# One program order for five engines laid out anew in a conv-scan mixer with a top-k expert layer

### Which function is being tuned?

```python
x = x + conv_ref(ln_c(x))            # per 32-channel quarter: 3x3 depthwise conv, SiLU, selective scan, norm, gate, 1x1; then norm, proj
t = to_tokens(x)                     # 2304 tokens of 128 channels per image
xn = ln_t(t)
affinity = softmax(xn @ gate)        # 16 experts
gating, index = top_k(affinity.T, 288)       # each expert takes its 288 best tokens
h = gelu(take(xn, index) @ w1 + b1)          # per expert 128 -> 128
ye = h @ w2 + b2
t = t + zeros.at[index].add(gating * ye)     # scatter-add of all experts into the tokens
```

### Which lines change?

The diff, cut to POOL's calls and to the turn of expert 1; the calls of the other engines are shuffled likewise:

```diff
--- before.py
+++ after.py
@@ -302,459 +302,459 @@
...
         gather(0)
         gather(1)
...
+    gather(2)
...
-    gather(3)
...
-    scatter(0)
...
-    gather(2)
...
-    scatter(1)
...
-    turn(1)
...
+    turn(1)
...
-    turned(1)
...
+    turned(1)
...
+    scatter(0)
     gather(4)
...
-    scatter(2)
...
+    gather(5)
...
+    scatter(1)
+    gather(3)
...
-    gather(5)
-    scatter(3)
...
-    gather(7)
...
+    scatter(2)
...
-    scatter_mixed(0)
...
-    gather(6)
...
+    gather(7)
...
+    scatter(3)
...
+    gather(6)
+    scatter_mixed(0)
...
-    scatter(4)
...
-    gather(8)
...
-    scatter(5)
...
-    gather(10)
...
-    scatter(6)
...
-    gather(9)
...
-    scatter(7)
...
-    gather(11)
...
-    scatter_mixed(1)
...
-    gather(13)
-    scatter(8)
...
-    gather(12)
...
+    gather(9)
+    scatter(4)
+    gather(8)
+    scatter(5)
...
+    gather(10)
+    scatter(6)
...
-    scatter(9)
...
-    gather(14)
...
-    scatter(10)
...
-    gather(15)
...
-    scatter(11)
...
-    scatter_mixed(2)
...
+    scatter(7)
+    gather(11)
+    scatter_mixed(1)
+    scatter(8)
+    gather(12)
+    scatter(9)
+    gather(13)
+    scatter(10)
+    gather(15)
+    scatter(11)
+    gather(14)
+    scatter_mixed(2)
     scatter(12)
...
     scatter(13)
     scatter(14)
     scatter(15)
...
+    gather(16)
...
-    gather(16)
-    scatter_mixed(3)
...
-    gather(17)
...
+    scatter_mixed(3)
+    gather(17)
...
```

More of the change, by code:

```diff
@@ L304, in step @@
         gather(1)
+    scale_mixed(0)
+    gather(2)
     q.lg_scale(s)
-    q.lg_shift(s)
+    fetch(1)
     q.lg_exp(s)
-    q.lg_norm(s)
-    gather(3)
+    f.load(nxt, other)
+    layer2(0)
     m.conv(s, 0, 0)
+    m.conv(s, 0, 1)
     m.conv(s, 0, 3)
-    m.conv(s, 0, 1)
     m.conv(s, 0, 2)
     m.conv(s, 0, 4)
-    m.conv(s, 0, 5)
-    layer2(0)
     ka = q.bank7()
     q.affinity_turn(s, ka)
[L319 to L322, removed]
+    m.conv(s, 0, 5)
+    q.lg_shift(s)
+    q.lg_norm(s)
     weigh(0)
-    scatter(0)
     q.begin_search(s)
@@ L327, in step @@
     q.ahead(s, 0)
-    m.conv(s, 1, 3)
+    m.conv(s, 1, 0)
     m.conv(s, 1, 1)
     total(0)
+    m.z(s, par, 0, 0)
+    turn_mixed(0)
     m.z(s, par, 0, 1)
[L332 to L336, removed]
     decide(0)
     q.count(s, 1, ka)
+    q.affinity_copy(s, ka)
+    turn(0)
+    m.conv(s, 1, 3)
     total(1)
+    m.pre(s, 0)
+    m.u(s, 0)
+    turned_mixed(0)
+    m.zs(s, 0)
     q.ahead(s, 1)
@@ L342, in step @@
     q.count(s, 2, ka)
[L343 to L350, removed]
-    gather(2)
[L352 to L355, removed]
-    scatter(1)
     m.conv(s, 1, 4)
-    m.conv(s, 1, 5)
     k1 = m.bank7()
     m.fc1(s, par, k1)
+    m.conv(s, 1, 2)
+    turned(0)
+    m.relu1(s, k1)
+    q.ahead(s, 2)
+    m.clamp(s, 0)
+    total(2)
+    m.conv(s, 1, 5)
     decide(2)
+    m.conv(s, 2, 0)
@@ L362, in step @@
+    m.conv(s, 2, 3)
+    layer2(1)
+    m.conv(s, 2, 1)
     q.count(s, 3, ka)
+    total(3)
     q.ahead(s, 3)
[L364 to L368, removed]
-    turn(1)
[L370 to L373, removed]
+    weigh(1)
     decide(3)
     q.count(s, 4, ka)
+    m.conv(s, 2, 2)
+    m.conv(s, 2, 4)
+    m.conv(s, 2, 5)
+    turn(1)
+    m.z(s, par, 1, 0)
+    tables()
+    m.soft(s, 0)
+    total(4)
     m.delta(s, 0)
-    total(4)
@@ L378, in step @@
-    m.z(s, par, 1, 1)
     q.ahead(s, 4)
-    turned(1)
-    turn(2)
     decide(4)
     q.count(s, 5, ka)
+    m.z(s, par, 1, 1)
+    m.z(s, par, 2, 0)
+    layer1(0)
+    turn(2)
+    m.u(s, 1)
+    m.z(s, par, 2, 1)
+    turned(1)
+    m.u(s, 2)
+    total(5)
+    layer2(2)
+    m.pre(s, 1)
+    m.du(s, 0)
     q.ahead(s, 5)
     m.zs(s, 1)
-    layer1(0)
+    layer2(3)
+    m.spread_b(s, 0)
+    decide(5)
+    weigh(2)
+    total(6)
     before(0)
     turned(2)
-    m.z(s, par, 2, 0)
-    m.du(s, 0)
@@ L391, in step @@
[L391 to L395, removed]
-    m.zs(s, 2)
[L397 to L401, removed]
+    layer1(1)
+    m.pre(s, 2)
+    q.count(s, 6, ka)
+    q.ahead(s, 6)
+    m.clamp(s, 1)
+    decide(6)
+    total(7)
+    turn(3)
+    m.dbu(s, 0)
+    q.count(s, 7, ka)
+    weigh(3)
+    rest(0)
+    q.normalise(s, 0)
+    m.zs(s, 2)
     tables()
+    m.decay(s, 0)
+    q.affinity_rows(s)
+    m.soft(s, 1)
@@ L403, in step @@
     before(1)
[L404 to L409, removed]
-    gather(4)
-    m.pre(s, 2)
-    scatter(2)
[L413 to L416, removed]
+    turned(3)
+    scatter(0)
+    gather(4)
+    gather(5)
+    m.clamp(s, 2)
+    q.ahead(s, 7)
+    scatter(1)
+    gather(3)
+    layer1(3)
+    turn_mixed(1)
     raw(0)
-    gather(5)
-    scatter(3)
-    turn_mixed(1)
+    before(3)
+    m.soft(s, 2)
     turned_mixed(1)
-    m.spread_b(s, 0)
@@ L423, in step @@
-    m.clamp(s, 2)
-    m.soft(s, 2)
-    q.ahead(s, 7)
+    layer1(2)
+    turn(4)
     decide(7)
     m.delta(s, 1)
[L428 to L431, removed]
-    gather(7)
[L433 to L439, removed]
     blend(0)
     m.spread_b(s, 1)
+    total(8)
+    m.spread_c(s, 0)
+    m.scan(s, 0)
+    q.count(s, 8, ka)
+    m.du(s, 1)
     q.ahead(s, 8)
+    m.delta(s, 2)
     decide(8)
+    before(2)
@@ L444, in step @@
+    scatter(2)
+    turned(4)
     gelu(0, 2)
-    m.du(s, 1)
+    summed(0)
+    m.dbu(s, 1)
     layer2(4)
-    m.scan(s, 0)
+    layer1(4)
+    turn(5)
+    m.spread_b(s, 2)
+    weigh(4)
     q.count(s, 9, ka)
-    summed(0)
-    scatter_mixed(0)
-    m.spread_c(s, 0)
-    weigh(4)
-    m.delta(s, 2)
-    total(9)
-    layer2(5)
-    m.spread_b(s, 2)
-    fetch(0)
-    gather(6)
+    layer2(5)
+    total(9)
+    m.spread_c(s, 1)
+    layer2(6)
+    q.normalise(s, 1)
+    before(4)
+    turned(5)
@@ L459, in step @@
+    q.ahead(s, 9)
+    m.du(s, 2)
+    weigh(5)
+    decide(9)
+    gather(7)
+    m.dbu(s, 2)
+    scatter(3)
     k2 = m.bank7()
     m.fc2(s, k2)
-    q.ahead(s, 9)
-    decide(9)
-    before(4)
+    rest(1)
+    m.spread_c(s, 2)
+    total(10)
+    turn(6)
+    q.normalise(s, 2)
     tables()
-    turn(5)
-    weigh(5)
-    turned(5)
+    m.decay(s, 1)
+    m.sex(s, k2)
+    raw(1)
     scale_mixed(1)
-    m.dbu(s, 1)
-    m.spread_c(s, 1)
-    layer2(6)
+    gather(6)
+    scatter_mixed(0)
@@ L472, in step @@
+    fetch(0)
+    weigh(6)
     q.count(s, 10, ka)
-    total(10)
     m.hc(s, 0)
[L475 to L480, removed]
     q.ahead(s, 10)
     decide(10)
-    m.dbu(s, 2)
-    m.decay(s, 1)
+    layer1(5)
+    turn(7)
     m.decay(s, 2)
[L486 to L489, removed]
+    turned(6)
     before(5)
[L491 to L494, removed]
-    scatter(4)
-    turn(7)
@@ L497, in step @@
-    turned(6)
     turned(7)
-    m.scan(s, 2)
     layer1(6)
@@ L502, in step @@
     blend(1)
+    layer1(7)
+    flip(0)
+    total(11)
+    m.yc(s, 0)
+    m.scan(s, 1)
+    q.count(s, 11, ka)
     summed(1)
-    layer1(7)
     before(7)
-    flip(0)
     flipped(0)
+    gelu(1, 7)
+    m.sq2(s, 0)
+    m.scan(s, 2)
+    tables()
+    m.rstd2(s, 0)
+    q.ahead(s, 11)
+    decide(11)
     m.hc(s, 1)
     m.hc(s, 2)
-    total(11)
-    fetch(1)
     layer2(7)
-    q.ahead(s, 11)
-    decide(11)
+    m.var2(s, 0)
+    total(12)
     q.count(s, 12, ka)
-    gather(8)
-    fetch(2)
+    m.yc(s, 1)
     m.se(s, k2)
     q.ahead(s, 12)
[L520 to L523, removed]
     decide(12)
     weigh(7)
+    turn_mixed(2)
+    flip(1)
+    total(13)
     q.count(s, 13, ka)
[L527 to L531, removed]
-    scatter(5)
+    turn(8)
+    m.var2(s, 1)
+    layer2(9)
+    total(14)
     m.yn(s, 0)
-    total(13)
     q.ahead(s, 13)
     decide(13)
-    flip(1)
-    gather(10)
-    turn(8)
+    q.count(s, 14, ka)
+    turned_mixed(2)
     m.sq2(s, 1)
-    m.var2(s, 1)
-    q.count(s, 14, ka)
-    scatter(6)
+    scale_mixed(2)
+    flipped(1)
+    turned(8)
+    m.yc(s, 2)
     m.g(s, 0)
-    flipped(1)
-    put(1)
     q.ahead(s, 14)
-    layer2(9)
-    total(14)
-    turned(8)
-    gather(9)
     decide(14)
-    m.yc(s, 2)
-    scatter(7)
-    q.normalise(s, 1)
     m.rstd2(s, 1)
-    gather(11)
+    m.sq2(s, 2)
     weigh(9)
     layer2(8)
-    scale_mixed(2)
     q.above(s)
@@ L563, in step @@
     q.cross(s, kc)
-    m.sq2(s, 2)
-    scatter_mixed(1)
+    m.yn(s, 1)
+    q.bases(s, kc)
+    weigh(8)
+    q.ranks(s)
     m.var2(s, 2)
[L567 to L580, removed]
     m.g(s, 1)
     q.places(s)
+    rest(2)
+    f.cen1(nxt, other, 0)
+    layer1(8)
+    turn(9)
+    f.cen1(nxt, other, 1)
@@ L583, in step @@
+    m.rstd2(s, 2)
+    raw(2)
+    f.sq1(nxt, 0)
+    turned(9)
+    before(8)
     kp = q.bank7()
     q.places_turn(s, kp)
-    f.sq1(nxt, 0)
+    turn(10)
+    f.var1(nxt, 0)
+    m.yn(s, 2)
+    f.sq1(nxt, 1)
     turned(10)
-    m.yn(s, 2)
-    f.var1(nxt, 0)
     f.rstd1(nxt, 0)
     q.digits(s, kp)
-    f.cen1(nxt, other, 1)
-    f.sq1(nxt, 1)
-    m.g(s, 2)
     kh0 = q.bank7()
     q.hot(s, 0, kh0)
-    gather(13)
-    scatter(8)
-    layer2(10)
     f.var1(nxt, 1)
     layer1(9)
-    q.hot_scale(s, 0, kh0)
```

(157 more changed lines are left out.)

### What does the profiler show before the change?

One profiled execution on the slowest core, in us unless ns is written; L12 is line 12 of the kernel. 1 busy time (PEld: TensorE's weight loads), 2 busy tenths in 40 slices (PEclk: granted clock), 3 DMA queues, 4 the chain that ended last, 5 costly groups with the idle time before them and its releaser, 6 DMA issues.

```text
span 2513.6 us, 41808 instructions
## 1 busy us (share of the span) xinstructions
PE 1940.5 (77%) x12104; PEld 1163.7 (46%) x12104; DVE 1762.1 (70%) x4446; ACT 1610.5 (64%) x3141; POOL 1576.9 (63%) x1169
## 2 busy tenths in 40 slices
PE   2787888888887889888888888787888888746551
PEld 1333455554544545455445554444555555534331
DVE  2469796878787787869687878778696868653000
ACT  2455586767767677768676776767686867545220
POOL 0000276858677776768686867777686858676763
PEclk8988999999999999999999999999999999855555
DMA  3130435363546455454646454645546363434332
GB/s 101 48 97 22 116 59 111 79 151 78 122 87 135 87 131 103 109 123 83 150 80 151 82 119 83 141 86 121 111 102 131 79 150 61 85 63 88 54 64 52
DMA packets 275584, 244.85 MB, mean 97 GB/s; under 512 B 46240, under 2 KB 245264, under 8 KB 273040
## 3 DMA queue, kind: packets, MB, share of 16 engines
q0 software_dynamic: 101376, 80.29, 23.3%
q1 hardware_dynamic: 173968, 161.69, 22.4%
HBM read 83.71 MB, written 99.16 MB: 73 GB/s over the span
## 4 chain that ended last, share of the span: by engine, by line
PE 25%; issue 21%; POOL 15%; DMA 14%; DVE 13%; ACT 10%; SPq 2%; POOLq 0%; DVEq 0%; ACTq 0%
POOL acc_dram L1035 8%; DMA acc_dram<-Y,IDA 8%; PE psum L1561 8%; POOL G L1016 5%; DMA GM<-rows_dram,IDX 3%; DVE hots L1437 3%; PE psum L1586 2%; PE psum L1779 2%; DVE DH L1324 2%; PE psum L1671 2%; PE psum L1595 1%; ACT hots L1168 1%; SPq L931 1%; DMA G<-rows_dram,IDX 1%; PE psum L1790 1%
## 5 line engine op out<-in xcount | busy, mean ns | idle before, releaser
L1035 POOL DMA_INDIRECT acc_dram<-Y,IDA x512 | 848.1, 1656 | 375.2 <-DMA acc_dram<-Y,IDA 159.3
L1016 POOL DMA_INDIRECT G<-rows_dram,IDX x512 | 559.4, 1092 | 448.0 <-issue 430.1
L1437 DVE TENSOR_SCALAR_CACHE_REDUCE hots<-A,cand 96x384 f32<-96x384 f32 x720 | 400.8, 604 | 23.0 <-ACT A L1157 16.8
L1548 DVE TENSOR_TENSOR Y<-psum,GT 128x256 f32<-128x256 f32 x256 | 108.0, 422 | 215.1 <-PE psum L1790 156.4
L1561 PE MATMUL psum<-SQ,m_all 128*128 128x384 f32 x576 | 224.5, 514 | 38.1 <-ACT SQ L1074 26.7
L1561 PE MATMUL psum<-U,m_all 128*128 128x384 f32 x576 | 220.6, 513 | 11.5 <-DVE U L1364 5.8
L1202 ACT ACTIVATE PH<-psum,b1s 128x288 f32<-128x288 f32 x256 | 126.4, 494 | 147.7 <-PE psum L1780 143.9
L1779 PE MATMUL psum<-XG,w1s 128*128 128x256 f32 x512 | 188.9, 455 | 26.3 <-ACT PH L1202 10.8
L1177 ACT ACTIVATE XG<-psum 128x256 f32<-128x256 f32 x256 | 97.2, 380 | 152.7 <-PE psum L1773 151.7
L1586 PE MATMUL psum<-stack,wconv 96*32 96x384 f32 x1536 | 159.4, 546 | 30.1 <-DMA stack<-XS 18.6
L1790 PE MATMUL psum<-w2s,PH 128*128 128x128 f32 x1024 | 176.0, 300 | 0.0
(11 more groups left out here) (205 smaller groups left out, 4620.9 us busy)
## 6 DMA issues: line engine op xcount, KB each, us to landing
stack<-XS SPq DMA_DIRECT2D x384, 100.0 KB
rows_dram<-XT SPq DMA_DIRECT2D x16, 1296.0 KB, 7.3
X<-in_x SPq DMA_DIRECT2D x16, 1152.0 KB, 6.2
acc_dram<-XT SPq DMA_DIRECT2D x16, 1152.0 KB
FT<-acc_dram SPq DMA_DIRECT2D x96, 192.0 KB, 3.0
out<-OT SPq DMA_DIRECT2D x96, 192.0 KB
DH<-XS SPq DMA_DIRECT2D x96, 100.0 KB
DU<-XS SPq DMA_DIRECT2D x96, 100.0 KB
```

The costliest lines, as they stand in the source:

```text
L1016: nc.gpsimd.indirect_dma_start(G[e % NG][:, c, :], None, rows_dram[of], bass.IndirectOffsetOnAxis(IDX[of][:, col:col + 1], 0)).then_inc(ga ...
L1035: nc.gpsimd.indirect_dma_start(acc_dram, bass.IndirectOffsetOnAxis(IDA[of][:, col:col + 1], 0), Y[e % NY][:, c, :], None, compute_op=ALU.a ...
L1437: last = v.tensor_scalar((GT1, EQ1, P1)[i], A[:], cand[:, i + 1:i + 2].bitcast(F32), 0.0, ALU.is_ge, ALU.add, accum_out=cnt[:, i:i + 1])
```

### What were the times without the change?

| | us |
|---|---|
| median of three runs | 2518.71 (2514.89 to 2521.6) |
| span of the profiled execution | 2513.6 |
| PE busy | 1940.5 (77%) |
| DVE busy | 1762.1 (70%) |
| ACT busy | 1610.5 (64%) |
| POOL busy | 1576.9 (63%) |

### What was expected?

POOL's queue was taken to bound the steady step. The 2519 us of before plus 40 us for one more bare scatter a step gave 2559, and a little for gather 5 made 2563 us, range 2500 to 2610.

### Did it help?

Run time went up by 4.4%.

The new order takes 2624.8 us against 2518.9 us: 1.0435 times as long (95% interval 1.038 to 1.049), 106 us more. 2563 us was forecast, at most 2610.

The account below looks back on a forecast made before the run.

Parts of the forecast that it names:

- the limit where the change acts: POOL's queue bounds the steady step of 136.4 us: about 98.6 busy, 21.6 in gaps, 16 in waits.
- A bare scatter: In POOL's queue, a scatter directly following another scatter waits 2.52 to 2.76 us; one following a gather waits 0.30 us.
- One more bare scatter a step: In POOL's queue, six scatters a step directly follow another, before five; about 2.5 us a step, 16 x 2.5 = 40 us.
- Gathers that stand ahead of their buffers: In POOL's queue, gathers 4 and 5 stand earlier; gather 5 may wait for its tile, nothing to 2 us a step.
- What else moves, on PE, DVE and ACT: Moves on these engines lie mostly beside the POOL queue; a few microseconds either way in the first two steps.
- The way to end on the other side: Scatters 12 to 15 earlier, first two steps shorter: 2 us a step and 15 us less, 2472 us; faster, chance 0.2.

Follow-up runs that it names:

- the second half of POOL's new order: Old list, but POOL has scatter 7 behind 6, scatter 8 behind mixed 1, gather 14 ahead of mixed 2, gather 9 behind scatter 7: 2572.1 us, ratio 1.021.
- the first half: Old list, but POOL has gather 2 first, gathers 4 and 5 together ahead of scatter 1, gather 3 behind them, scatter 4 behind mixed 0: 2576.1 us, ratio 1.023.

### Why was the prediction wrong?

The direction was right, and so was the limit where the change acts: POOL's queue set the step before (137.0 us, transfers 0.30 us apart), and POOL's new order alone, with the calls of all other engines in the list of before, costs 103 of the 106 us. That is the main cause. The size was wrong: 44 us were forecast. In each of eleven full steps the kernel after takes 9.1 us more, and POOL's waits grow by as much, from 16.1 to 25.2 us a step. Of the 9.1 us, 2.6 net stand at scatters directly behind another scatter, 5.2 at two gathers that stand ahead of the buffers they need, and 1.3 net elsewhere. Point by point:

- **A bare scatter, one directly behind another scatter, waits some 2.5 us.** This held: scatter 7 waits 3.0 us and scatter 8 2.2 us a step on average, and mixed scatter 2, which a gather now covers, 2.7 us less. The Trainium skill (DMA: Bandwidth & Descriptors, "Anatomy of one DMA") puts about 2 us of a transfer issued from GpSimd down to a fixed cost, most of it completion; the trace comes near it, with no wait under 2.41 us at the six bare scatters of eleven steps. Waits there also reach 7.05 us, at scatter 13 of the kernel after, in a row that names no scatter as its cause.
- **One more bare scatter a step costs 16 times 2.5 us, 40 us.** The price a step was right (2.6 us net), but by the eleven full steps it makes some 28 us, and it leaves out that other scatters then wait longer too. With only the second half of POOL's new order, which has the same count of bare scatters and no gather ahead of its buffer, the kernel took 52 us more, and POOL's waits grew by 4.7 us a step, 2.3 of them net at the bare scatters. With only the first half it took 56 us more.
- **Gathers that stand ahead of their buffers cost nothing to 2 us a step, some 4 us in the sum.** This step failed. Only gather 5 was looked at. In the new kernel POOL waits 4.7 us a step at gather 5 and 0.5 us at gather 9, some 57 us in eleven steps; with POOL's order alone it is 0.7 and 4.1 us. A wait for a buffer in the middle of a full queue delays all behind it, gather 3 behind gather 5 and gather 8 behind gather 9, though these two need buffers that are released earlier. Over the whole run the gathers' wait for ACT, which releases the buffers, rose from 13.6 to 94.8 us.
- **What else moves, on PE, DVE and ACT, lies mostly beside the POOL queue.** This step failed too, and it did not name SyncE at all. With POOL's order put back and all else new the kernel still took 2576 us, 57 us more than before. With SyncE's order put back as well it took 2546 us: 30 us for SyncE's order, 26 us for that of the compute engines. In the kernel after SyncE sends the stack that the first convolution needs (shifted copies of the image) behind the slots (the result of the top-k search, which goes out to DRAM and back), and in one step PE stands 4.6 us for it.
- **The way to end on the other side: the tail of scatters 12 to 15 comes earlier, and the first two steps become shorter.** Neither came. Scatters 12 and 13 wait 3.1 us a step more, and the start took 426 us for 424 us.

The parts do not add up across lists. POOL's order costs 103 us when the other engines keep the list of before, but putting it back in the new list returns only 49 us (2625 to 2576); SyncE's costs 10 us in the old list and 30 us in the new one. The runs fit two loops of nearly the same length, POOL's round and the loop from the end of one image's norm through SyncE, convolution and the engines' work to the next: where one is longer, a delay on the other is hidden. Putting back POOL's order alone left 57 us, SyncE's alone 75 us, both together 26 us. This is argued and not shown, for no run measures the length of the second loop. Nor is it all, since POOL's own waits depend on the list too: with all new but SyncE's order it waits 2.1 us a step at gather 5 and 0.6 us at gather 9, less than the 4.8 us of both in the old list.

Part of PE's time goes to its clock. From 1280 to 1292 us of the kernel after PE is busy 4.28 of 12 us and its granted clock averages 0.66; over the next 7 us, busy again, it is 0.61, and 40 matmuls of the convolution take 5.94 us. Before, at 1.00, 48 of them take 4.08 us. After, then before:

```profile
1280.00:1292.00 12.00, 4.28 (x21) 3.24 (x19) 8.73 (x36) 6.56 (x10) 5.87 (x5) 0.66 0.66 140
1292.00:1299.00 7.00, 6.70 (x50) 2.15 (x53) 0.00 (x0) 0.26 (x1) 5.48 (x6) 0.61 0.84 214
```

```profile
1237.47:1241.55 4.08, 4.08 (x50) 1.52 (x50) 3.69 (x14) 3.14 (x5) 1.99 (x2) 1.00 0.66 167
```

The Trainium skill (TensorE: Matmul & The Clock Gate, "Part 1: The HAM clock gate") says that the clock is gated by how busy PE has lately been, between 1.2 and 2.4 GHz; the trace agrees, with averages between the two levels around and behind the wait. How much of the 106 us this is, no run separates.

What stays open: which moves of the compute engines make the 26 us; why other scatters wait longer beside a bare one, in the two halves that took 52 and 56 us; and how much of the 103 us is due to gathers 5 and 9. Their share is read from POOL's waits, for no run puts these two alone back in their places, and the two halves, neither with gather 9 ahead of its place, already add up to 108 us.

### What carries over to other kernels?

In a queue that is never free, read for each transfer what it waits for and whether that wait needs something further back in the same queue; a gather pulled ahead of its buffer's release waits, and holds up its neighbours, and the engine's busy time does not tell it (POOL 1576.9 us before, 1579.4 us after). Before calling the other engines' order free, list the second-longest loop with its length, here perhaps the one through SyncE's queue, for it may take over as soon as the first is mended. And price a reordering by exchanging one queue at a time, in the old list and in the new: the two prices differ (103 and 49 us here).

### What did the runs show of the hardware?

A plain transfer of 100 KB holds SyncE's queue for about 0.6 us, so the twelve of one stack take 7.6 to 8.9 us in the steps shown and the three stacks of a step some 24 us. The bytes alone do not set this: the 1.3 MB store of the rows holds the queue for 0.37 us and lands 7.0 us after its issue (median in the kernel after).

The order in that queue does not alone decide which of its waiters is late; the distance in time counts too. In the kernel after the slots' store (144 KB) goes out 0.9 to 4.5 us behind the row store over the first fourteen images, and the load that waits for it follows after 4.2 to 6.1 us. With the same order in SyncE's queue but the other engines' calls as before, it goes out 5.0 to 14.6 us behind the row store, and the load follows after 1.8 to 3.1 us. In the kernel before, where it goes out over 24 us behind, it is 1.9 to 3.3 us.
